# Gathering expert rows after a counted number of stores, and combining all eight token tiles on TensorE three rows per state

## The edit

VectorE counts the slots in use and turns that into a semaphore value; GpSimd waits for that many stores instead of all of them before its first gather, and takes the buffers that are free early (`dt_sb`, `dtu`) for tiles 0 and 1. The buffers that hold expert weights (`xw`) serve tiles 2 and 3, behind waits of their own. One 512 KB DMA fills the end of `slot_y` ahead of the loop. TensorE combines all eight tiles, three rows behind each state, from state 6 to state 29; the VectorE chain of tile 7 is gone, and ScalarE's diagonals and decays are put in the matching order. VectorE and ScalarE each copy two of the last four tiles out of PSUM.

```diff
+        stores = sb("stores", [1, 1], I32)
-        rows = [xw[:, 0]..., xw[:, 1]..., dt_sb[:, 0:DT]..., dtu[:, 0:DT]...]
+        rows = [dt_sb[:, 0:DT]..., dtu[:, 0:DT]..., xw[:, 0]..., xw[:, 1]...]
+        FIRST = 6
@@ sync
             for i in range(2):
                 load_w(i, i)
+            sp.dma_start(slot_y[TILES * P:].rearrange("(a p r) d -> a p (r d)", a=2, p=P), w_moe[0:2, :, 0:2 * DM]).then_inc(filled, 16)
...
+            sp.wait_ge(filled, 16)
             for j in range(2):
                 sp.wait_ge(yc_ok, PAIRS + j + 1 + C)
                 store_y(PAIRS // 2, j)
...
-                if t < NT - 1:
-                    sp.wait_ge(cb_out, t + 1)
+                if t in (5, 7):
+                    sp.wait_ge(fin, t // 2 - 1)
                 else:
-                    sp.wait_ge(fin, K + 1)
+                    sp.wait_ge(cb_out, t + 1 if t < 5 else NT - 2)
@@ gpsimd
-            for j in range(2):
-                pool.wait_ge(y_st[j], 16 * (PAIRS // 2 + 1) + 16)
-            pool.wait_ge(z_ps, G)
...
+            pool.wait_ge(counted, 3)
+            landed = pool.value_load(stores[0:1, 0:1], min_val=16, max_val=16 * (PAIRS // 2 + 1) + 16)
+            for j in range(2):
+                pool.wait_ge(y_st[j], landed)
+                pool.sem_inc(tick, 1)
             for t in range(NT):
+                if t == 2:
+                    pool.wait_ge(t_ok, PAIRS)
+                    pool.wait_ge(ye_ok, PAIRS + 2 + C)
+                    pool.wait_ge(z_ps, G)
                 if t >= 4:
                     pool.wait_ge(cb_ok, K * (t - 2))
@@ vector
+            nc.vector.tensor_scalar(tau[0:1], PS[4][0:1, P:P + TILES], float(E), None, ALU.is_lt, ALU.add,
+                                    accum_out=t_sum[:]).then_inc(counted, 1)
...
+            nc.vector.tensor_scalar(t_up[:], t_sum[:], 11.0, None, ALU.add).then_inc(counted, 1)
+            dve.wait_ge(counted, 2)
+            nc.vector.tensor_scalar(stores[:], t_up[:], 2, 4, ALU.logical_shift_right, ALU.logical_shift_left).then_inc(counted, 1)
...
-            t = NT - 1
-            dve.wait_ge(ld_res, 16)
-            dve.wait_ge(g_ld[t % 4], (t // 4 + 1) * 16 * K)
-            for k in range(K):
-                if k:
-                    dve.wait_ge(fin, k)
-                nc.vector.scalar_tensor_tensor(x_sb[:, t], rows[t % 4][:, k], c8[:, t, k:k + 1], x_sb[:, t],
-                                               ALU.mult, ALU.add).then_inc(fin, 1)
-            dve.wait_ge(fin, K)
-            dve.wait_ge(o_ps, 4)
-            nc.vector.tensor_tensor(x_sb[:, t], x_sb[:, t], OUT[t], ALU.add).then_inc(fin, 1)
+            for t in (5, 7):
+                dve.wait_ge(o_ps, t - 3)
+                nc.vector.tensor_copy(x_sb[:, t], OUT[t]).then_inc(fin, 1)
@@ scalar
-            for t in range(NT - 1):
-                for i in range(4):
-                    s = 4 * (t + 2) + i + 2
+            for t in range(NT):
+                for i in range(3):
+                    s = 3 * t + i + 8
                     if s < 2 * NS:
                         decay(G2 + s // NS, s % NS, s % 2)
                     if i == 1 and 1 <= t <= 4:
                         act.wait_ge(cb_ok, t * K + K)
                         output(t - 1)
-                    for k in (2 * i, 2 * i + 1):
+                    for k in range(3 * i, min(3 * i + 3, K)):
                         if t:
                             act.wait_ge(cb_ok, (t - 1) * K + k + 1)
                         nc.scalar.activation(diag[:, t % 2 * K + k], ident[:], ACT.Copy, scale=c8[:, t, k:k + 1]).then_inc(dg_ok, 1)
-            for t in range(4, NT - 1):
+            for t in (4, 6):
                 act.wait_ge(o_ps, t - 3)
                 output(t)
@@ tensor
-            for n in range(NS // 2):
-                sum_states(G2, n, hc_end, PART if n % PART == PART - 1 else 0)
-                ...
-            pe.wait_ge(ld_res, 16)
-            for s in range(NS // 2, 2 * NS):
-                n, i = s % NS, s % 4
-                sum_states(G2 + s // NS, n, hc_end, PART if n % PART == PART - 1 else 0)
-                combine(s // 4 - 2, (2 * i, 2 * i + 1))
+            for s in range(2 * NS):
+                n = s % NS
+                if s == FIRST:
+                    pe.wait_ge(ld_res, 16)
+                sum_states(G2 + s // NS, n, hc_end, PART if n % PART == PART - 1 else 0)
+                if s == 6:
+                    pe.wait_ge(yc_ok, PAIRS + 2 + C)
+                if s < NS // 2:
+                    for k in (s % 2 * 2, s % 2 * 2 + 1):
+                        project_out(s // 2, k)
+                if FIRST <= s < FIRST + 3 * NT:
+                    i = (s - FIRST) % 3
+                    combine((s - FIRST) // 3, range(3 * i, min(3 * i + 3, K)))
                 if s in PROJ:
                     ...
-            combine(NT - 2, range(K))
             pe.wait_ge(yz_ok, G)
-            for t in range(4, NT):
+            for t in (4, 5, 6, 7):
                 project_out(t, DT - 1).then_inc(o_ps, 1)
```

More of the change, by code:

```diff
@@ L112, in program @@
         tile_e = sb("tile_e", [1, TILES], I32)
+        t_sum = sb("t_sum", [1, 1])
+        t_up = sb("t_up", [1, 1], I32)
+        stores = sb("stores", [1, 1], I32)
         pair_e = sb("pair_e", [1, PAIRS], I32)
@@ L146, in program @@
         u_g = u[:].rearrange("p b d l -> p (b d) l")
[L147 to L150, removed]
+        rows = [dt_sb[:, 0:DT].rearrange("p g l -> p (g l)").rearrange("p (k d) -> p k d", k=K),
+                dtu[:, 0:DT].rearrange("p g l -> p (g l)").rearrange("p (k d) -> p k d", k=K),
+                xw[:, 0].rearrange("p (k d) -> p k d", k=K),
+                xw[:, 1].rearrange("p (k d) -> p k d", k=K)]
         room = xw[:].rearrange("p a b -> p (a b)")
@@ L171, in program @@
         pe_r, rt, ac_r = sem("pe_r"), sem("rt"), sem("ac_r")
-        paired, ids = sem("paired"), sem("ids")
+        paired, ids, counted, filled = map(sem, "paired ids counted filled".split())
         in_ps, in_ready, in_tap = sem("in_ps"), sem("in_ready"), sem("in_tap")
@@ L477, in _ @@
             nc.vector.scalar_tensor_tensor(pair_e[:], of_pair[:, :, 1], float(E), of_pair[:, :, 0], ALU.mult, ALU.add).then_inc(ids, 1)
+            dve.wait_ge(counted, 1)
+            nc.vector.tensor_scalar(t_up[:], t_sum[:], 11.0, None, ALU.add).then_inc(counted, 1)
+            dve.wait_ge(counted, 2)
+            nc.vector.tensor_scalar(stores[:], t_up[:], 2, 4, ALU.logical_shift_right, ALU.logical_shift_left).then_inc(counted, 1)
             for d in range(1, DT):
@@ L846, in _ @@
             act.wait_ge(ye_ok, PAIRS + 2 + C)
-            with act.Fori(1, NS // 4 + 1) as q:
+            with act.Fori(1, NS // 4) as q:
                 for j in range(2):
@@ L1098, in _ @@
             pe.wait_ge(hh_ok, PAIRS + 1 + C)
-            for n in range(NS // 2):
-                sum_states(G2, n, hc_end, PART if n % PART == PART - 1 else 0)
-                if n == 6:
-                    pe.wait_ge(yc_ok, PAIRS + 2 + C)
-                for k in (n % 2 * 2, n % 2 * 2 + 1):
-                    project_out(n // 2, k)
-            pe.wait_ge(ld_res, 16)
-            for s in range(NS // 2, 2 * NS):
-                n, i = s % NS, s % 4
-                sum_states(G2 + s // NS, n, hc_end, PART if n % PART == PART - 1 else 0)
-                combine(s // 4 - 2, (2 * i, 2 * i + 1))
+            for s in range(2 * NS):
[4 more added lines that the diff above has]
+                if s == 6:
+                    pe.wait_ge(yc_ok, PAIRS + 2 + C)
+                if s < NS // 2:
[4 more added lines that the diff above has]
+                    combine((s - FIRST) // 3, range(3 * i, min(3 * i + 3, K)))
                 if s in PROJ:
```

## The computation

```python
# x: (2, 512, 256) f32; 1024 tokens, so 8 token tiles of 128
xn = _layernorm(x)
# attention branch: d_inner 512 (4 blocks of 128 channels) x 2 batches = 8 groups, 16 states each
deltaA = jnp.exp(dt[..., None] * A)
deltaB_u = dt[..., None] * Bm[:, :, None, :] * x[..., None]
_, states = jax.lax.associative_scan(_scan_op, (deltaA, deltaB_u), axis=1)
y = jnp.sum(states * Cm[:, :, None, :], axis=-1) + x * D
y = y * z
attn = jnp.einsum('bld,ed->ble', y, out_proj_w)
# experts
topk_w, topk_idx = jax.lax.top_k(probs, TOP_K)
for each expert e: h = silu(xn @ w1.T) * (xn @ w3.T); o = h @ w2.T
ffn = sum over the 8 chosen experts of topk_w * o
out = x + attn + ffn
```

## Baseline

| What | Value |
|---|---|
| Median of 3 runs | 520.08 us (517.16 to 542.28) |
| The profiled execution's own time | 518.16 us |
| Its span | 516.4 us |
| TensorE busy | 421.4 us (82%) |
| VectorE busy | 430.1 us (83%) |
| ScalarE busy | 251.7 us (49%) |
| GpSimd busy | 294.6 us (57%) |
| Mean granted TensorE clock | 0.904 of full speed |
| Chain that ended last | PE 48%, DVE 27%, issue 12%, DMA 4%, POOL 3% |

### Profiler output for the unedited kernel

The page is one execution under the profiler, slowest core; times in us unless marked ns, Lnnn a source line. Parts: engine busy times, 40 slices in busy tenths (PEclk is TensorE's granted clock), DMA queues, the critical chain, the costliest instruction groups (busy, mean ns, idle before and its releaser), DMA issues.

```text
span 516.4 us, 8834 instructions
## 1 busy us (share of the span) xinstructions
PE 421.4 (82%) x2136; PEld 300.8 (58%) x2136; DVE 430.1 (83%) x647; ACT 251.7 (49%) x469; POOL 294.6 (57%) x260
## 2 busy tenths in 40 slices
PE   2977995057669999999999989999999598388877
PEld 2532432011157887787888867788788354155555
DVE  5569999899948988888899878889888899649874
ACT  1525295133335565565666655565566324143651
POOL 2000787777756666677445426766576377757650
PEclk9977999566669999999999989999999889669899
DMA  8999399622239999999999996999999433323321
GB/s 279 428 425 421 87 395 401 247 102 102 102 122 335 316 352 349 329 339 348 311 368 327 326 339 212 310 360 357 339 313 329 142 114 102 103 81 104 110 83 41
DMA packets 50809, 132.29 MB, mean 256 GB/s; under 512 B 7104, under 2 KB 11200, under 8 KB 48736
## 3 DMA queue, kind: packets, MB, share of 16 engines
q1 hardware_dynamic: 44640, 115.21, 62.3%
q0 software_dynamic: 6144, 16.79, 10.0%
HBM read 88.39 MB, written 43.58 MB: 256 GB/s over the span
## 4 chain that ended last, share of the span: by engine, by line
PE 48%; DVE 27%; issue 12%; DMA 4%; POOL 3%; ACT 2%; another core or an unknown queue 1%; SPq 1%; DVEq 1%; POOLq 0%; ACTq 0%
PE bank L1009 15%; PE bank L1020 7%; PE bank L979 6%; DVE bank L577 5%; PE bank L1036 5%; PE bank L1088 4%; PE bank L996 4%; PE bank L1093 3%; POOL mask L346 3%; DMA slot_y<-x_sb 3%; DVE u L386 2%; DVE hc L583 2%; DVE dbu L570 1%; DVE gt L597 1%; DVE dt_sb L538 1%
## 5 line engine op out<-in xcount | busy, mean ns | idle before, releaser
L339 POOL TENSOR_TENSOR dbu<-dtu,bc 128x512 f32 x80 | 102.2, 1279 | 93.1 <-DVE bank L577 82.8
L331 POOL DMA_INDIRECT slot_x<-x_sb,slot x64 | 69.5, 1086 | 68.7 <-DMA slot_x<-bc 49.5
L577 DVE TENSOR_TENSOR_SCAN bank<-dA,dbu 128x512 f32<-128x512 f32 x68 | 89.7, 1319 | 21.7 <-ACT dA L761 11.8
L761 ACT ACTIVATE dA<-dt_sb,a_neg 128x512 f32<-128x512 f32 (+1 forms) x68 | 49.3, 727 | 61.1 <-issue 40.8
L577 DVE TENSOR_TENSOR_SCAN bank<-bank,dbu 128x512 f32<-128x512 f32 x60 | 73.8, 1230 | 6.3 <-DVE hc L583 0.7
L1009 PE MATMUL bank<-x_sb,wring 128*128 128x128 f32 x528 | 66.6, 281 | 0.0
L1009 PEld LDWEIGHTS bank<-x_sb,wring 128*128 128x128 f32 x528 | 64.1, 198 | 0.5 <-issue 0.5
L583 DVE TENSOR_TENSOR hc<-bank,bc 128x512 f32<-128x512 f32 x90 | 61.8, 687 | 1.8 <-POOL mask L346 0.4
L1009 PE MATMUL bank<-x_sb,xw 128*128 128x128 f32 x512 | 62.4, 275 | 0.0
L1009 PEld LDWEIGHTS bank<-x_sb,xw 128*128 128x128 f32 x512 | 59.7, 192 | 0.0
L787 ACT COPY x_sb<-bank 128x512 f32<-128x512 f32 x66 | 38.7, 586 | 29.2 <-DMA slot_y<-x_sb 25.9
(11 more groups left out here) (172 smaller groups left out, 725.7 us busy)
## 6 DMA issues: line engine op xcount, KB each, us to landing
xw<-w_moe SPq DMA_DIRECT2D x64, 384.0 KB
wring<-w_moe SPq DMA_DIRECT2D x64, 384.0 KB, 5.1
slot_y<-x_sb SPq DMA_DIRECT2D x66, 256.0 KB, 5.5
slot_x<-bc SPq DMA_DIRECT2D x16, 1024.0 KB, 21.8
bc<-bc_dram SPq DMA_DIRECT2D x8, 1024.0 KB
xg<-slot_x SPq DMA_DIRECT2D x16, 512.0 KB
xw<-slot_x SPq DMA_DIRECT2D x16, 512.0 KB, 6.0
x_sb<-x SPq DMA_DIRECT2D x2, 512.0 KB, 4.1
```

What stands on the lines that cost most here:

```text
L331: pool.indirect_dma_start(slot_x, bass.IndirectOffsetOnAxis(ap=slot[:, t * K + k:t * K + k + 1], axis=0), x_sb[:, t, :], None).then_inc(sc ...
L339: nc.gpsimd.tensor_tensor(dbu[:, j], at(dtu, g), bc[:, bass.ds(n, 1), 0].rearrange("p a l -> p (a l)"), ALU.mult).then_inc(dbu_ok, 1)
L577: nc.vector.tensor_tensor_scan(H[:], dA[:, j] if fall is None else fall, dbu[:, j], 0.0, ALU.mult, ALU.add).then_inc(scan_ok, 1)
L761: nc.scalar.activation(dA[:, j] if fall is None else fall, at(dt_sb, g), ACT.Exp, scale=a_neg[:, bass.ds(g, 1), bass.ds(n, 1)].rearrange(" ...
```

## Expected

VectorE was taken to set the pace in the last 110 us, one state every 2.55 us wherever TensorE keeps up. Removed and added work summed to 3 to 5 us off, giving 515 us, range 507 to 521.

## Timing with the edit

Slower: a run takes 1.2% more time than it did.

The changed kernel takes 526.27 us (median of 10 runs, 523.53 to 535.99) against 519.80 us for the kernel before on the same chips (10 runs). The ratio is 1.0124, with a 95% interval of 1.0090 to 1.0157: slower, by 1.2%. Ratios here leave out executions that were disturbed as a whole (some 7 to 25 us longer, in nearly every kernel), which explains the highest times. The profiled execution took 527.43 us, its span is 525.7 us.

A forecast was written before the change was run, and what follows sets the result against it.

The forecast's parts named there:

- The 16 passes behind the last sum: End of the last stage: tile 6's 16 TensorE passes after the last sum go, some 3.0 us off the path.
- VectorE's work on tile 7: End of the last stage: it lay beside tile 6's passes, so removing it gives nothing more.
- The earlier gathers: Start of the gathers: the first loses its 5.59 us wait for the last stores; no gather should hold up a combine.
- Counting and the fill: Added store counting and 512 KB fill: together they cost under 1 us.
- Three rows for each state leave TensorE no slack: Last stage: a state costs TensorE about 2.5 us against VectorE's 2.55, so it no longer catches up after standing still.
- The last sum stays near 507, perhaps 1 us earlier: End of TensorE's state sums: despite tile 7's added 3.9 us, the last stays near 507, perhaps 1 us earlier.
- the strongest way to the other side: Last stage: TensorE's pauses, no longer made good, each push VectorE's decays back as well, giving 525 us.
- within 2% either way: Whole kernel: no change beyond 2%, chance 0.74; faster by over 2% 0.18, slower by over 2% 0.08.

## Review

### Why the prediction was wrong

The prediction was 515 us, with a range of 507 to 521; the time is 526.27 us.

- **The 16 passes behind the last sum.** Predicted: 3.0 us off. Measured: from the last sum's row to the end of the span 10.2 us before, 7.4 us after. This step was right. So was that VectorE's work on tile 7, which lay beside it, gives nothing: in the kernel before, VectorE waited 1.03 us for TensorE after it.
- **The earlier gathers.** Predicted: the wait of 5.59 us for the last stores goes. It went: the first gather came 2.5 us earlier in the span (406.89 against 409.39) although the loop ahead ended 2.5 us later. With this half of the change alone the kernel took 516.85 us, 0.6% less than before.
- **Counting and the fill.** Predicted: under 1 us for counting the stores and for the 512 KB fill of `slot_y`. No cost is seen: with both in place the stage started at 406.19 us in one kernel and 408.59 in another, 406.09 before.
- **Three rows for each state leave TensorE no slack.** Predicted: about 2.5 us of work against VectorE's 2.55 for each state, estimated from TensorE's own pass. Right as a load at first, somewhat high after that: with the gathers left out TensorE was busy 22.77 of 23 us and then 41.29 of 48, which is 2.5 and then 2.2 us for each of VectorE's states of 2.54. (The estimate has six passes of combines behind each state; a tile's 16 passes spread over three states are 5.3.)
- **"The last sum stays near 507, perhaps 1 us earlier."** This is the step that failed. It stood at 518.34, 12.15 us later. The prediction had seen that TensorE stands still with nothing to release it and said that it would no longer catch up, and then put the work added ahead of the last sum at nothing. From the stage's first scan to the end of the last sum TensorE worked 74.8 us before and 82.2 after, as 39 more passes stand there (tile 7's and those that used to follow the sum), and it stood still for 26.4 us before and 28.6 after. So the added 7.4 us of work went onto the end whole, with 2.2 us more of standing still; the other 2.5 us are the stage's later start. The prediction named the case as the strongest way to the other side and gave it 525 us, close to what was measured, but left it outside its range. That the change came out within 2% either way, as forecast, is no merit of the mechanism: the sign is the other one.

The main cause of the measured outcome: GpSimd's unbroken stream of gathers holds TensorE back, and the change takes away the slack that made that good. The stage has three such hold-ups: while gathers are issued one every 1.25 us, TensorE's passes come to start 1.4 to 2.8 us apart instead of 0.216, and its signals reach the engines that wait for them 10 to 23 us after the starts of the rows that send them. With the 64 gathers left out, and TensorE's instructions the same, the changed kernel takes 500.29 us, 26 us less, and VectorE's two long stops (13.62 and 8.69 us) are gone. With the gathers kept but GpSimd waiting for landing after each tile's eight, they are gone too, and the last scan stands at 499.15 instead of 511.97, though the kernel took 529.88 us, as the gathers themselves then ended too late. Both kernels have these hold-ups: from the first scan of the stage to the last it is 92.5 us before and 103.4 in the changed kernel, but 81.1 with the gathers left out. The half of the change that adds the third row for each state and moves the first combine to state 6 costs 2.0% alone (ratio 1.0202, 1.0025 to 1.0379).

How it costs has two sides. The first combine now stands ahead of the sum of state 7, and the decays are issued less far ahead, so VectorE stops ahead of state 12 rather than 16: 13.62 us instead of 9.77, and 8.69 instead of 1.02 (ahead of state 24) at the second hold-up. This side shows in the scans but not in the time: with the first combine moved back to state 8, three rows kept, VectorE first stopped ahead of state 15 and its last scan stood at 504.94, yet the time was 525.79 us, as TensorE added the last state only at 517. The side that decides is TensorE's own: it leaves its third hold-up, at 501 us, with eight states still to add (six of them with combines), some 18 us of work without a stop (501.06 to 519.4); in the kernel before, with two rows for each state, it left the hold-up at 502 with two. This is read from the traces: tile 7 on TensorE with two rows for each state was not tried, so the added work and its density are not told apart.

That the stream of indirect DMAs does it is shown by the time without them. That its lasting matters is shown by the traces with pauses, one of each kernel, and not by their times. Through what it acts (the path of the signals, that of the instructions, or the recording of both) is not shown: the engines that waited for different signals of TensorE went on in the same moment, which fits a queue that empties, but that is argued only. A wait for code to be loaded does not fit: the profile lists such transfers at 428 to 430 us and then only at 456 to 458, after TensorE had gone on at 453.7, and none between 458 and 484, where the second hold-up lies; in the kernel before one at 446 to 448 lies inside the first hold-up, which lasts to 454.7. It also wasn't tried whether a pause of GpSimd without waiting for landing would do.

### What to carry to other kernels

Before work is moved onto an engine that is "82% busy", look for stretches in which it stands still with nothing to release it, and ask what other engine runs an unbroken stream there; slack beside such stretches is what pays for them. Breaking a long stream of GpSimd's indirect DMAs is worth a try where there is time for the pauses, but no faster kernel was shown here: with a wait for landing after every eight gathers the stops went and the time was 529.88 us; after every sixteen it was 514 to 526 us. Placing the stream where TensorE's signals aren't awaited was not tried. Where a wait lasts far longer than the row it waits for explains, compare the moment of release among all engines: here three of them went on within 0.5 us of each other, which pointed away from their own code.

### What the runs showed of the hardware

- While GpSimd issued gathers one after another (one every 1.25 us), TensorE's signals came to reach other engines 10 to 23 us after the starts of the rows that send them, and matmul passes started 1.4 to 2.8 us apart instead of 0.216. In the changed kernel the first late signal is that of a row 24 us into the first stream (at 431.08), and in the second that of one at most 12 us into it (at 466.31). With a wait of 2.1 us for landing after every eight gathers no signal was late; with one after every sixteen, signals came 8 to 11 us after the starts of their rows in the second and third stream.
- In the changed kernel the hold-ups ended 3 to 5 us after the last gather of each stream was issued: at 448.76, 473.75 and 497.72 us, and TensorE's waiting partners or TensorE itself went on at 453.7, 477.5 and 501.1. With the first combine at state 8 one ended 1.5 us after an issue, with the next gather 1.73 us behind it, so a long pause is not needed for it.
- VectorE and ScalarE showed nothing of the kind: VectorE's scans stayed at 1.23 us, 2.54 apart, and ScalarE's decays at 0.72 us, through every stream as long as their operands were there.
